# Mask and row maximum of attention scores as one VectorE instruction per head

## The diff under test

TensorE no longer adds masks to the max tiles. VectorE runs one `tensor_tensor_reduce` per head: it adds the mask (bf16, in SBUF) to the scores (fp32, in PSUM), multiplies by -1, writes the result back in place, and takes the minimum of it along the row, which is the negated maximum. The causal mask becomes a 128x1024 tile that is zero but for its last 128 columns; it lies over the space of early weights, and GpSimd writes it when the last reader of these is done. The transposed score tiles keep their mask matmuls.

```diff
-        caus_n = sb("causal_n", [P, P], BF16)
...
-        a_w = sb("a_qkv_w", [P, 3 * D])
-        a_qk = sb("a_qk_w", [P, 2 * D])
+        a_early = sb("a_qkv_w", [P, 5 * D])
+        a_w, a_qk = a_early[:, 0:3 * D], a_early[:, 3 * D:5 * D]
+        caus_n = a_early[:, 0:S // 2].bitcast(BF16)
...
@@ pe_max_tile
-            mask = loc_n if g.plan.local else caus_n
             bank = D_RING.fill(pe, "max", "core")
             stride = 1024 // len(heads)
-            m = nk if g.plan.local else P
...
-                                          stop=False, skip_group_check=True)
-            per_bank = max(1, 512 // stride)
-            for u in range(0, len(heads), per_bank):
-                part = bank[:, u * stride:(u + per_bank) * stride].rearrange("p (h k) -> p h k", h=per_bank)
-                mm = nc.tensor.matmul(part[:, :, nk - m:nk], idb[:, :],
-                                      mask[:, None, mask.shape[1] - m:].broadcast_to([P, per_bank, m]),
-                                      start=False, stop=True, skip_group_check=True)
+                                          stop=True, skip_group_check=True)
             mm.then_inc(D_RING.full, 1)
...
@@ VectorE, core()
+                    if g.n == 0:
+                        dve.wait_ge(s_local, 1)
+                    elif g.n == B * HG:
+                        dve.wait_ge(s_causal, 1)
                     src = D_RING.take(dve, "max")[:, :].rearrange("p (h k) -> p h k", h=nh)
-                    v.tensor_reduce(nmax[:, heads[0]:heads[0] + nh, qb], src[:, :, 0:nk], AX.X, ALU.max,
-                                    negate=True).then_inc(D_RING.empty, 1)
+                    mask = loc_n if p.local else caus_n
+                    for u, j in enumerate(heads):
+                        own = src[:, u, 0:nk]
+                        last = v.tensor_tensor_reduce(out=own, in0=own, in1=mask[:, mask.shape[1] - nk:], scale=-1.0,
+                                                      scalar=-2.0 * NEG, op0=ALU.add, op1=ALU.min,
+                                                      accum_out=nmax[:, j:j + 1, qb])
+                    last.then_inc(D_RING.empty, 1)
...
@@ GpSimd
-            keep(caus_n[:, :], [[-1, P]], 0, 1)
...
+            D_RING.wait_drained(pool, "a1 v")
+            link(g_.memset(caus_n, 0.0))
+            keep(caus_n[:, S - P:S], [[-1, P]], 0, 1).then_inc(s_causal, 1)
```

More of the change, by code:

```diff
@@ L354, in program @@
         s_pstep, s_dstep = sem("pool_step"), sem("dve_step")
+        s_causal = sem("causal_mask_ready")
         s_wready, s_order = sem("weights_ready"), sem("a_columns_ordered")
@@ L1538, in _ @@
             g_.memset(VALL[:, :, :, HD:HD + 1], 1.0).then_inc(s_local, 1)
-            for ap in (caus_n, caus_t, lat_m[:, :, :].rearrange("p t l -> p (t l)"), halves):
+            for ap in (caus_t, lat_m[:, :, :].rearrange("p t l -> p (t l)"), halves):
                 g_.memset(ap[:, :], 0.0)
```

## The computation

```python
# layer a: local window
w = WINDOW                                   # 128
dist = q_pos[:, :, None] - k_gpos[:, None, :]
allowed = (dist > 0) & (dist <= w) & (k_gpos[:, None, :] >= 0)
scores = jnp.einsum('bhnqd,bhnkd->bhnqk', qb, kb) * scale
scores = jnp.where(allowed, scores, NEG)
attn = jax.nn.softmax(scores, axis=-1)
...
# ffn layer, used twice: causal
a = jnp.einsum('bhqd,bhkd->bhqk', q, k) * hd ** (-0.5)
mask = jnp.triu(jnp.ones((s, s), dtype=bool), 1)
a = jax.nn.softmax(jnp.where(mask, -1000000000.0, a), axis=-1)
out = jnp.einsum('bhqk,bhkd->bhqd', a, v).transpose(0, 2, 1, 3).reshape(b, s, d)
```

## Baseline

| what | value |
|---|---|
| time, median of 3 runs | 1093.41 us (1077.91 to 1102.6) |
| time of the profiled execution itself | 1078.2 us |
| its span | 1076.4 us, 16936 instructions |
| granted TensorE clock, mean | 0.923 of full speed |
| TensorE matmul busy | 939.9 us, 87% |
| VectorE busy | 677.7 us, 63%, 1199 instructions |
| ScalarE busy | 506.3 us, 47% |
| GpSimd busy | 100.7 us, 9% |
| chain that ended last | TensorE 51%, VectorE 23%, issue 16%, DMA 3% |
| of it, line 1102 (row maximum) | 11% |
| causal mask matmuls of the max tiles, line 454 | 448, 90.7 us busy |
| local mask matmuls of the max tiles, line 454 | 128, 39.2 us busy |
| row maximum, line 1102 | 416, 425.8 us busy |

### Its profile

How to read it: one execution, slowest core, us unless ns; L and a number is a source line. 1 busy time by engine, 2 the same in 40 slices (tenths; PEclk the granted TensorE clock), 3 DMA queues, 4 the chain that set the end, 5 groups by cost and what they waited for, 6 DMA issues and landing times.

```text
span 1076.4 us, 16936 instructions
## 1 busy us (share of the span) xinstructions
PE 939.9 (87%) x6769; PEld 469.0 (44%) x6769; DVE 677.7 (63%) x1199; ACT 506.3 (47%) x936; POOL 100.7 (9%) x114
## 2 busy tenths in 40 slices
PE   5699899898988999988898988888989898899957
PEld 2356465453424333434544334345443343443335
DVE  6485756765786776765646747756467577466333
ACT  3234254462444665535345654443357544356721
POOL 5012200030003000010010300100103001000010
PEclk9899799997979999979999989889999997899988
DMA  3514311114101031100000041101000400010000
GB/s 107 121 44 128 106 46 46 45 46 123 46 18 29 23 113 35 45 1 23 23 23 23 2 126 35 30 0 24 23 24 20 126 23 23 7 40 24 20 1 20
DMA packets 54750, 47.96 MB, mean 45 GB/s; under 512 B 7624, under 2 KB 54416, under 8 KB 54544
## 3 DMA queue, kind: packets, MB, share of 16 engines
q1 hardware_dynamic: 52816, 46.33, 15.8%
q10 hardware_dynamic: 1856, 0.55, 0.2%
HBM read 32.81 MB, written 13.63 MB: 43 GB/s over the span
## 4 chain that ended last, share of the span: by engine, by line
PE 51%; DVE 23%; issue 16%; DMA 3%; ACT 2%; SPq 2%; ACTq 1%; POOL 1%; POOLq 0%; DVEq 0%
DVE neg_max L1102 11%; PE pv_bank L498 11%; PE max_bank L447 9%; PE score_bank L474 8%; PE max_bank L454 3%; PE score_bank L479 3%; DMA k_rows<-qk_parts 2%; PE max_bank L520 2%; PE max_bank L705 2%; PE max_bank L721 2%; PE max_bank L660 2%; DVE stats L1115 1%; SPq L1456 1%; PE score_bank L510 1%; PE score_bank L528 1%
## 5 line engine op out<-in xcount | busy, mean ns | idle before, releaser
L888 ACT ACTIVATE probs<-score_bank 128x512 f32<-128x512 f32 (+1 forms) x728 | 398.9, 581 | 426.0 <-PE score_bank L479 301.3
L1102 DVE TENSOR_REDUCE neg_max<-max_bank 128x4 f32<-128x1024 f32 (+7 forms) x416 | 425.8, 1046 | 230.5 <-PE max_bank L454 229.0
L447 PE MATMUL max_bank<-k_rows,q_rows 72*128 72x256 bf16 (+3 forms) x1024 | 235.1, 329 | 69.0 <-DVE neg_max L1102 43.8
L474 PE MATMUL score_bank<-q_rows,k_rows 74*128 74x512 bf16 (+3 forms) x1056 | 269.8, 322 | 2.0 <-ACT probs L888 0.7
L498 PE MATMUL pv_bank<-probs,v_all 128*9 128x512 f32 (+3 forms) x2112 | 220.0, 491 | 0.8 <-ACT probs L888 0.5
L474 PEld LDWEIGHTS score_bank<-q_rows,k_rows 74*128 74x128 bf16 x1056 | 92.2, 101 | 176.5 <-issue 78.5
L447 PEld LDWEIGHTS max_bank<-k_rows,q_rows 72*128 72x128 bf16 x1024 | 86.0, 102 | 166.8 <-DVE neg_max L1102 73.4
L1518 POOL TENSOR_TENSOR nscale<-spread,neg_half 128x8 f32<-128x8 f32 x12 | 19.8, 1650 | 765.7 <-DVE spread L1310 419.9
L454 PE MATMUL max_bank<-causal_n,ident_b 128*128 128x128 bf16 (+1 forms) x448 | 90.7, 238 | 0.0
L479 PE MATMUL score_bank<-causal_t,ident_b 128*128 128x128 bf16 (+2 forms) x352 | 87.0, 247 | 0.0
L454 PEld LDWEIGHTS max_bank<-causal_n,ident_b 128*128 128x128 bf16 x448 | 45.4, 103 | 49.2 <-issue 10.8
(11 more groups left out here) (209 smaller groups left out, 788.9 us busy)
## 6 DMA issues: line engine op xcount, KB each, us to landing
q_rows<-qk_parts SPq DMA_DIRECT2D x144, 96.0 KB
k_rows<-qk_parts SPq DMA_DIRECT2D x144, 96.0 KB
qk_parts<-qk_split SPq DMA_DIRECT2D x24, 384.0 KB, 3.8
qk_parts<-qk_split SPq DMA_DIRECT2D x12, 256.0 KB, 3.9
b_qkv_w<-L_attn_b_w_qkv SPq DMA_DIRECT2D x1, 1536.0 KB, 7.6
x<-L_attn_a_x SPq DMA_DIRECT2D x2, 512.0 KB, 5.6
out<-x SPq DMA_DIRECT2D x2, 512.0 KB, 3.2
q_rows<-neg_max_rows SPq DMA_DIRECT2D x48, 8.0 KB
```

What stands on the lines that cost most here:

```text
L447: mm = nc.tensor.matmul(bank[:, at + k:at + k + w], QA[g.par][0:KROWS, qb // HQ, j, qb % HQ * P:(qb % HQ + 1) * P], KA[g.par][0:KROWS, j, ...
L474: mm = nc.tensor.matmul(bank[:, at:at + nq], KA[g.par][:, j, kb * P:(kb + 1) * P], QA[g.par][:, c, j, q0 - c * CH:q0 - c * CH + nq], start ...
L888: nc.scalar.activation(PR[:, half + heads[0]:half + heads[0] + nh, 0:nq], bank[:, 0:nh * nq].rearrange("p (h q) -> p h q", h=nh), ACT.Exp, ...
L1102: v.tensor_reduce(nmax[:, heads[0]:heads[0] + nh, qb], src[:, :, 0:nk], AX.X, ALU.max, negate=True).then_inc(D_RING.empty, 1)
```

## Timing with the edit

New time over old: 1.034, so slower.

The changed kernel takes 1122.53 us (median of 4 runs, 1121.74 to 1125.25) against 1093.84 us of the kernel before in the same series: 1.034 times as long, 95% interval 1.022 to 1.047. It is slower. Every ratio in this document is taken over the executions within 1.5% of their kernel's fastest, every median over all of them, so a ratio isn't the quotient of the two medians (1.026 here).

What follows compares the result with a forecast made beforehand. The prediction took TensorE to set the pace in the attention stages; about 18 us from the causal stages and 4 us from the local sum to 22 us, from 1093 to 1071 us, between 1045 and 1110 us.

Steps and rivals of the forecast that it cites:

- That TensorE sets the pace, and that the masks stand in its stream: Attention stages: the chain of waits gives TensorE 51%, VectorE 23%; every mask matmul stands in TensorE's fixed order.
- TensorE is relieved of some 55 us: Max tiles: 576 mask matmuls go, the causal ones about 23 and 7 us of TensorE's stream, the local about 27.
- VectorE from 678 to about 735 us, four heads of 256 from 1.22 to 1.70 us, at the prices of plain instructions: Max tiles on VectorE: 768 instructions for 416, priced as plain reductions and additions, about 55 us more in all.
- What VectorE takes back: Max tiles: after VectorE's longer work, about 18 of 29 us come through in causal stages, 4 of 27 in local.
- The strongest way to the other side: VectorE's fused instruction costs 0.15 us more each, 115 us over 768; about 1125 us; slower by over 2% 0.23.
- the forecast's reckoning by columns: TensorE's mask matmuls priced by width: 384 of 128 columns about 23 us, 64 of 256 about 7, 128 of 512 about 27.

## Review

### Why the prediction was wrong

The main cause of the slower time (1122.5 us, 1.034 times the kernel before, where 1071 us was forecast) is the granted clock of TensorE, which falls from 0.923 to 0.855 when the mask matmuls are taken out; that takes back more than their absence gives. With 448 zero-weight matmuls in place of the causal masks, and VectorE's new instruction kept, the clock was 0.915 and the time 1.005 of the kernel before. VectorE's longer hold of each bank is the second cause. Net of the saved matmuls the two weigh about the same: 1.2% for the masks gone alone, 1.4% for the new instruction alone.

- **That TensorE sets the pace, and that the masks stand in its stream.** The runs agree. In each kernel, span less half of its time at the lower level is what the span would be at full clock if TensorE were the limit everywhere. It is 993.5 us for the kernel before, 943.7 us without the masks (49.8 us less) and 962.0 us without the causal masks alone (31.5 us less). The forecast had 55 us for all masks and 30 us for the causal ones (it took all 128 local masks as 512 columns wide, but 16 of them have 256, which makes 1 us). So far as that assumption holds, the relief was sized well and did arrive, counted in cycles.
- **The step that failed: "TensorE is relieved of some 55 us", taken at the clock of the kernel before.** That saved time stays saved only while the clock stays. With 560 of the 576 mask matmuls gone and VectorE untouched, the mean granted clock went from 0.923 to 0.863, the time at the lower level from 166 to 300 us. Half of the added 134 us is at most 67 us lost, 14 us more than the 53 us that left; the time rose by 1.2% (1098.8 us against 1083.6 us) where the forecast needed it to fall. With only the causal masks gone it went to 0.88 and the time stayed (ratio 1.003, interval 0.999 to 1.008). In the changed kernel the clock was 0.855, the time at the lower level 326 us, 160 us more than before: up to 80 us lost for 55 us saved. The clock separates all executions in which it was recorded: 0.902 to 0.934 in the 63 of kernels that have matmuls in the places of the causal masks, 0.843 to 0.888 in the 22 of kernels that don't.
- **The proof from the other side.** When matmuls with zero weights took the places of the masks in the changed kernel, the clock was 0.925 again and the time 1101.8 us; with the causal ones alone (448 matmuls, 30 us of stream) it was 0.915 and 1090.4 us, 0.5% above the kernel before where the change was 3.4% above. Adding work to TensorE took 2.8% off.
- **That the clock follows from waiting for VectorE** was the first theory after the result. It fell: without the causal masks TensorE's idle time was 139.5 us for 136.5 us and the clock 0.88; with the new instruction and zero-weight matmuls in all places of the masks it was 157.7 us and the clock 0.925. In the changed kernel it was 170.4 us at 0.855, and with zero-weight matmuls for the causal masks 167.4 us at 0.915.
- **VectorE from 678 to about 735 us, four heads of 256 from 1.22 to 1.70 us, at the prices of plain instructions.** The sizes were met, 734.0 us and 1.64 us, but in part by luck. The forecast set 0.424 us four times one behind the other. Plain reductions overlap: four of 256 took 1.42 us, and with the split alone VectorE had 697.7 us. The fused instruction is dearer than a plain one, and its 36 us made up the rest.
- **What VectorE takes back.** The forecast gave it some 33 us of the 55. Alone, with matmuls in the places of all masks, it cost 1.4% (0.8 to 2.1), about 16 us, so it was priced too high rather than too low. The split into one plain reduction per head, alone, cost 1.0% (0.6 to 1.4); whether the fused instruction adds to that is within the intervals.
- **The strongest way to the other side, 1125 us by 0.15 us more for each accumulated result.** The time was met by chance; the mechanism wasn't. A readout of 0.139 us is there 768 times, 107 us in all, but VectorE's busy time rose by 56 us only, since most readouts run beside the next row's instruction.

The two single effects, 1.2% and 1.4%, add to 2.6%; the change measured 3.4% (2.2 to 4.7). Whether they only add, or VectorE's longer hold lowers the clock further once the masks are gone (0.855 for 0.863), is within the spread and stays open. What exactly in the mask matmuls keeps the clock up is open as well: their weights can be zero, but no run changed their shape, or their number other than by whole stages.

The Trainium skill says that the clock gate goes by how busy TensorE has been recently (TensorE: Matmul & The Clock Gate, section "What's actually happening"). The direction agrees with the runs: fewer matmuls, lower clock, 0.923 to 0.863. The busy time of TensorE in the profile doesn't order the clocks, though: it is 87% in the kernel without causal masks, at 0.88, and 86% in the one with zero-weight matmuls and the new instruction, at 0.925; there the measurement decides. By the Trainium skill (TensorE: Matmul & The Clock Gate, section "Terms") the penalty is about the throttled time times one less the clock ratio, here one half. The spans fit that: corrected by half of the low time, they show 49.8 us and 31.5 us of relief where the forecast's reckoning by columns gives 53 us and 30 us.

### What to carry to other kernels

Before taking small matmuls out of a TensorE stream whose granted clock is below 1 on average, note the time at the lower level: it can move by more than the matmuls cost. Price such a removal in cycles and the clock separately, and try a version that keeps zero-weight matmuls in their place before blaming the engine that took over the work. Splitting a reduction over four heads into four instructions makes it longer (1.42 us for 1.22 us at 1024 elements), and here, in a ring of two banks, it cost 1.0% of the kernel's time. Price instructions in a row by the distance of their starts, not by their durations.

### What the runs showed of the hardware

- The same kernel spreads with its clock. In the 17 of 19 runs of the kernel before, on one chip, that lie within 1.5% of the fastest, the fastest took 1073.3 us at a mean clock of 0.934 and the slowest 1087.4 us at 0.910: 14.1 us for 0.024, some 6 us for each hundredth. In a span of 1076.4 us a hundredth less is 22 us more at the lower level, half of which is 11 us; so half of the low time is rather an upper bound of what the clock costs.
- Matmuls whose weights are all zero hold the granted clock as the real masks do (0.925 and 0.923, the first with the new VectorE instruction).
- A fused add and minimum, fp32 in PSUM with bf16 from SBUF and the result written back in place, takes 1.24 us for 1024 elements, 1.18 us from one to the next, where a plain reduction takes 1.22 us, and 0.46 us for 256 where a plain one takes 0.42 us; its accumulator readout of 0.14 us runs beside the next row.
